# Three coarse synthesis products at half the columns in a bank of their own, added while the image is evicted, and a new order of steps

**Trace summary.** The page is one execution under the profiler, slowest core; times in us unless marked ns, Lnnn a source line. Parts: engine busy times, 40 slices in busy tenths (PEclk is TensorE's granted clock), DMA queues, the critical chain, the costliest instruction groups (busy, mean ns, idle before and its releaser), DMA issues.

```text
span 1923.7 us, 49050 instructions
## 1 busy us (share of the span) xinstructions
PE 1743.9 (91%) x16742; PEld 1286.5 (67%) x16742; DVE 1448.5 (75%) x4932; ACT 1350.2 (70%) x3808; POOL 1153.0 (60%) x1291
## 2 busy tenths in 40 slices
PE   1755899999999999999999999999999999999975
PEld 1733577677777777777776767777777777776753
DVE  1371687787888888788887888888888888888774
ACT  0112677788777777777788777777777788877763
POOL 0007667666667776667766667766677666666600
PEclk7867999999999999999999999999999999999997
DMA  9402211222222222212222222222122222222200
GB/s 227 159 4 52 54 42 48 62 54 57 57 56 56 62 62 62 53 47 56 62 54 57 56 54 59 62 62 60 47 50 61 57 58 56 55 55 54 56 12 12
DMA packets 98074, 113.75 MB, mean 59 GB/s; under 512 B 22721, under 2 KB 60066, under 8 KB 97570
## 3 DMA queue, kind: packets, MB, share of 16 engines
q1 hardware_dynamic: 97826, 110.61, 22.5%
HBM read 26.62 MB, written 8.42 MB: 18 GB/s over the span
## 4 chain that ended last, share of the span: by engine, by line
PE 48%; DVE 27%; POOL 7%; ACT 6%; issue 6%; SPq 4%; DMA 3%; DVEq 0%; POOLq 0%; ACTq 0%
PE bank L688 24%; PE bank L794 5%; DVE arena L1202 4%; DVE ptr_l L1210 3%; PE bank L783 3%; PE bank L781 3%; DVE arena L1321 3%; PE bank L928 3%; DMA rot<-rq 2%; DVE es L1359 2%; ACT arena L503 2%; PE bank L805 2%; POOL arena L460 2%; POOL rot L456 2%; DVE th L1343 2%
## 5 line engine op out<-in xcount | busy, mean ns | idle before, releaser
L503 ACT ACTIVATE arena<-arena,nm 128x129 f32<-128x129 f32 (+1 forms) x1024 | 456.7, 452 | 142.5 <-DVE nm L1202 139.4
L452 POOL TENSOR_TENSOR arena<-rq,cos 128x256 f32<-128x256 f32 (+1 forms) x384 | 343.4, 908 | 278.3 <-ACT rq L494 278.3
L456 POOL TENSOR_TENSOR rot<-rot,sin 128x512 f32<-128x512 f32 x256 | 324.9, 1269 | 192.2 <-DMA rot<-rq 192.2
L1210 DVE TENSOR_TENSOR ptr_l<-bank,ptr_h 128x384 f16<-128x384 f32 x512 | 279.6, 551 | 178.3 <-ACT ptr_h L513 178.3
L688 PE MATMUL bank<-xt_h,weights 128*128 128x256 f16 x2048 | 382.3, 275 | 12.4 <-ACT rq L494 9.1
L1202 DVE CUSTOM_DVE_ANT_0 arena<-bank,bias 128x129 f32<-128x129 f32 (+1 forms) x1024 | 315.4, 352 | 64.3 <-PE bank L783 49.7
L460 POOL TENSOR_TENSOR arena<-arena,rot 128x256 f32<-128x256 f32 (+1 forms) x384 | 331.5, 877 | 37.3 <-POOL rot L456 0.9
L494 ACT ACTIVATE rq<-bank,bqk 128x256 f32<-128x256 f32 x512 | 214.6, 472 | 168.3 <-PE bank L688 138.5
L688 PE MATMUL bank<-xt_l,weights 128*128 128x256 f16 x1024 | 281.3, 275 | 0.0
L513 ACT ACTIVATE ptr_h<-bank 128x384 f16<-128x384 f32 x512 | 248.3, 485 | 23.9 <-PE bank L794 18.2
L794 PE MATMUL bank<-eye,arena 128*128 128x128 f32 x1536 | 260.0, 282 | 1.7 <-DVE ptr_l L1210 1.5
(11 more groups left out here) (186 smaller groups left out, 3210.4 us busy)
## 6 DMA issues: line engine op xcount, KB each, us to landing
rot<-rq SPq DMA_DIRECT2D x1024, 64.0 KB, 2.0
arena<-in_x SPq DMA_DIRECT2D x4, 2048.0 KB, 18.2
xin<-in_x SPq DMA_DIRECT2D x32, 256.0 KB, 3.1
hr<-hr SPq DMA_DIRECT2D x32, 256.0 KB, 2.4
out<-h SPq DMA_DIRECT2D x64, 128.0 KB, 1.9
arena<-in_L_attn_w_qkv SPq DMA_DIRECT2D x2, 1536.0 KB, 6.5
arena<-in_L_attn_w_out SPq DMA_DIRECT2D x1, 1024.0 KB, 9.9
arena<-in_L_ffn_w_gate SPq DMA_DIRECT2D x1, 1024.0 KB, 6.3
```

Of the source, the lines that this page charges most:

```text
L452: ins = pool.tensor_tensor(dst, rq[:, g % 2, :, cols], cos[:, cols].unsqueeze(1).broadcast_to([P, 2, cols.stop - cols.start]), ALU.mult)
L456: pool.tensor_tensor(r, r, sin[:, :].unsqueeze(1).broadcast_to([P, 2, SIDE]), ALU.mult).then_inc(t2_ready, 1)
L503: act.activation(cols, cols, ACT.Exp, bias=nm[:, t, h:h + 1], scale=-1.0, accum_out=rs[:, t, h:h + 1]).then_inc(e_done, 1)
L1210: tt(ptr_l[:, h % PTR_RING], pt_bank[u % 2][:, 0:3 * P].rearrange("p (b n) -> p b n", b=3), ptr_h[:, h % PTR_RING], ALU.subtract).then_inc ...
```

**Timings so far.**

- median of three executions: 1929.69 us (1925.01 to 1931.16)
- the profiled execution: 1925.48 us, its span 1923.7 us
- TensorE (PE) busy: 1743.9 us, 91% of the span
- VectorE (DVE) busy: 1448.5 us, 75%
- ScalarE (ACT) busy: 1350.2 us, 70%
- GpSimd (POOL) busy: 1153.0 us, 60%
- share of the last chain: PE 48%, DVE 27%, POOL 7%, ACT 6%, issue 6%

**Reference program.**

```python
rec = cur * aw[:, :, None]
for (h, v, d), (Wd, bd) in zip(reversed(details), det_params):
    flat = jnp.stack([h, v, d], axis=1).reshape(B, -1)
    w = jax.nn.softmax(flat @ Wd + bd, axis=-1)
    rec = _idwt2(rec, h * w[:, 0, None, None], v * w[:, 1, None, None], d * w[:, 2, None, None])
...
h = jnp.concatenate([cls, h], axis=1)
h = h + attn(layernorm(h))
h = h + ffn(layernorm(h))      # down(act_quant(silu(gate) * up)), all weights ternary
```

**Modification.** The synthesis is cut in two. `synthesise` is now the one fine product (512 columns, `b_bank`). A new piece `coarse` makes the three coarse products at 256 columns, accumulated in the first half of `u_bank`; ScalarE copies them to a new tile `pair_sum` (`coarse_out`), and the eviction of the image moves from ScalarE to VectorE, which adds `b_bank` and `pair_sum`, each of whose columns it reads twice. `rinv` gets a second buffer. The lists of all five engines are put in a new order; the lists also start at another point of the loop, so that many pieces have another index and the same place. Of the three long lists the part around the change is shown, the lists of SyncE and GpSimd are shown whole.

```diff
--- before.py
+++ after.py
@@ -138,6 +138,7 @@
         s1 = sb("s1", [P, T, 128])
         s2 = sb("s2", [P, T, 64])
         s3 = sb("s3", [P, T, 32])
+        pair_sum = sb("pair_sum", [P, T, 128])
         op_now = sb("op_now", [P, OPS, BLOCK])
         rowop = sb("rowop", [P, OPS, P])
         blocks = sb("blocks", [P, 4, BLOCK])
@@ -160,7 +161,7 @@
 
         nm = sb("nm", [P, T, HEADS])
         rs = sb("rs", [P, T, HEADS])
-        rinv = sb("rinv", [P, T, 4])
+        rinv = sb("rinv", [P, 2, T, 4])
         ptr_h = sb("ptr_h", [P, 2, 3, P], F16)
         ptr_l = sb("ptr_l", [P, 2, 3, P], F16)
         ao = sb("ao", [P, 2, T, 4 * DH])
@@ -239,6 +240,7 @@
         prep, prep_done = sem("prep"), sem("prep_done")
 
         x_in, rowop_ready, syn_ready = sem("x_in"), sem("rowop_ready"), sem("syn_ready")
+        coarse_ready, coarse_out_done = sem("coarse_ready"), sem("coarse_out_done")
         var_ready, rstd_ready, h_ready, hr_ready = sem("var_ready"), sem("rstd_ready"), sem("h_ready"), sem("hr_ready")
         hr_moved, xn_ready, chain_a = sem("hr_moved"), sem("xn_ready"), sem("chain_a")
 
@@ -381,18 +383,18 @@
                     sp.dma_start(out[s - 2, 1 + t * P:1 + (t + 1) * P, :], h2[:, hp, t, :]).then_inc(out_done[hp], 16)
 
             def step(s):
-                rotate(s - 1, 6)
-                load(s + 1)
+                rotate(s, 2)
                 store(s - 3, 1)
-                rotate(s - 1, 7)
-                rotate(s, 0)
-                rotate(s, 1)
-                rotate(s, 2)
                 rotate(s, 3)
                 rotate(s, 4)
+                load(s + 2)
+                move(s)
+                rotate(s, 5)
+                rotate(s, 6)
                 store(s - 2, 0)
-                rotate(s, 5)
-                move(s - 1)
+                rotate(s, 7)
+                rotate(s + 1, 0)
+                rotate(s + 1, 1)
 
             for s in range(-4, IMAGES + 6):
                 step(s)
@@ -418,6 +420,7 @@
                     pool.wait_ge(ops_ready, 1)
                 else:
                     pool.wait_ge(syn_ready, a)
+                    pool.wait_ge(coarse_ready, a)
                 pool.tensor_copy(op_now[:, :, :], ops[:, bass.ds(a, 1), :, :].rearrange("p a o r -> p (a o) r")).then_inc(coeffs, 1)
                 pool.wait_ge(x_in, 16 * (a + 1))
                 pool.tensor_tensor(s1[:, :, :], xin[:, :, 0::2], xin[:, :, 1::2], ALU.add).then_inc(coeffs, 1)
@@ -471,18 +474,18 @@
 
             pool.wait_ge(prep_done, 1)
             def step(s):
-                row_operators(s + 1)
-                rotate(s, 0)
-                add_bias(s)
-                rotate(s, 1)
-                rotate(s, 2)
-                rotate(s, 3)
-                token_rstd(s - 1)
                 rotate(s, 4)
                 image_rstd(s + 1)
                 rotate(s, 5)
                 rotate(s, 6)
                 rotate(s, 7)
+                row_operators(s + 2)
+                rotate(s + 1, 0)
+                add_bias(s + 1)
+                rotate(s + 1, 1)
+                rotate(s + 1, 2)
+                token_rstd(s)
+                rotate(s + 1, 3)
 
             for s in range(-4, IMAGES + 6):
                 step(s)
@@ -561,13 +564,13 @@
                 act.wait_ge(v_ready, 4 * b + v + 1)
                 act.activation(vh[b % 2][:, v // 2, (v % 2) * 512:(v % 2 + 1) * 512], b_bank[:, :], ACT.Copy, scale=1.0 / WSCALE).then_inc(vh_done, 1)
 
-            def image_out(a):
+            def coarse_out(a):
                 if not image(a):
                     return
-                act.wait_ge(syn_ready, a + 1)
+                act.wait_ge(coarse_ready, a + 1)
                 if a:
-                    act.wait_ge(hr_ready, a)
-                act.activation(hh[:, :, :], b_bank[:, :].rearrange("p (t n) -> p t n", t=T), ACT.Copy).then_inc(h_ready, 1)
+                    act.wait_ge(h_ready, a)
+                act.activation(pair_sum[:, :, :].rearrange("p t n -> p (t n)"), u_bank[:, 0:SIDE], ACT.Copy).then_inc(coarse_out_done, 1)
 
             def round_tokens(e):
                 if not block(e):
@@ -615,66 +618,66 @@
...
-                to_rotate(s, 4)
-                exps(s - 1, 8)
-                weights_hi(s - 1, 5)
-                round_tokens(s - 1)
-                weights_hi(s - 1, 6)
-                image_out(s + 1)
-                tokens_out(s - 1)
-                attended_hi(s - 1, 0)
...
+                weights_hi(s, 5)
+                coarse_out(s + 2)
+                to_rotate(s + 1, 4)
+                round_tokens(s)
+                tokens_out(s)
+                weights_hi(s, 6)
+                tanh(s, 0)
+                attended_hi(s, 0)
+                to_rotate(s + 1, 5)
...
@@ -840,12 +843,20 @@
                 if a:
                     pe.wait_ge(rq_ready, 8 * (a - 1) + BEFORE_SYN)
                 pe.wait_ge(rowop_ready, a + 1)
-                for o, (src, n) in enumerate(((xin, 256), (s1, 128), (s2, 64), (s3, 32))):
+                pe.matmul(b_bank[:, :], rowop[:, 0, :], xin[:, :, :].rearrange("p t n -> p (t n)"), start=True, stop=True).then_inc(syn_ready, 1)
+
+            def coarse(a):
+                if not image(a):
+                    return
+                if a >= 3:
+                    pe.wait_ge(out_ready, 2 * a - 5)
+                pe.wait_ge(rowop_ready, a + 1)
+                for o, (src, n) in enumerate(((s1, 128), (s2, 64), (s3, 32))):
                     rhs = src[:, :, :].rearrange("p t n -> p (t n)")
                     if o > 0:
-                        rhs = rhs.unsqueeze(2).broadcast_to([P, T * n, SIDE // n])
-                    ins = pe.matmul(b_bank[:, :], rowop[:, o, :], rhs, start=o == 0, stop=o == OPS - 1)
-                ins.then_inc(syn_ready, 1)
+                        rhs = rhs.unsqueeze(2).broadcast_to([P, T * n, 128 // n])
+                    ins = pe.matmul(u_bank[:, 0:SIDE], rowop[:, o + 1, :], rhs, start=o == 0, stop=o == 2)
+                ins.then_inc(coarse_ready, 1)
 
             def project(b, g):
                 if not image(b):
@@ -881,6 +892,8 @@
                     return
                 if e:
                     pe.wait_ge(out_ready, 2 * e - 1)
+                if image(e + 2):
+                    pe.wait_ge(coarse_out_done, e + 3)
                 pe.wait_ge(xq_ready, e + 1)
                 for kc in range(KC):
                     for t in range(T):
@@ -938,76 +951,77 @@
...
-                attention_out(s - 1, 0)
-                out_transposes(s - 2, 3)
-                values(s - 1, 1)
-                project(s, 3)
-                transposes(s - 1, 3)
-                scores(s - 1, 3)
-                values(s - 1, 2)
-                transposes(s - 1, 4)
-                attention_out(s - 1, 1)
-                values(s - 1, 3)
-                attention_out(s - 1, 2)
-                project(s, 4)
-                transposes(s - 1, 5)
-                scores(s - 1, 4)
-                transposes(s - 1, 6)
-                values(s - 1, 4)
-                synthesise(s + 1)
-                turn_tokens(s - 1)
-                scores(s - 1, 5)
-                out_transposes(s - 1, 0)
-                transposes(s - 1, 7)
-                values(s - 1, 5)
-                project(s, 5)
-                gate_up(s - 1, 0)
-                transposes(s - 1, 8)
-                values(s - 1, 6)
-                project(s, 6)
-                transposes(s - 1, 9)
-                values(s - 1, 7)
-                gate_up(s - 1, 1)
-                project(s, 7)
-                scores(s - 1, 6)
-                transposes(s - 1, 10)
-                project_v(s, 0)
-                out_transposes(s - 1, 1)
-                values(s - 1, 8)
-                values(s - 1, 9)
-                gate_up(s - 1, 2)
...
+                attention_out(s, 0)
+                values(s, 2)
+                values(s, 3)
+                attention_out(s, 1)
+                transposes(s, 4)
+                attention_out(s, 2)
+                project(s + 1, 3)
+                coarse(s + 2)
+                transposes(s, 5)
+                project(s + 1, 4)
+                transposes(s, 6)
+                scores(s, 4)
+                synthesise(s + 2)
+                turn_tokens(s)
+                out_transposes(s, 0)
+                values(s, 4)
+                values(s, 5)
+                gate_up(s, 0)
+                project(s + 1, 5)
+                transposes(s, 7)
+                values(s, 6)
+                gate_up(s, 1)
+                project(s + 1, 6)
+                transposes(s, 8)
+                scores(s, 5)
+                values(s, 7)
+                project(s + 1, 7)
+                gate_up(s, 2)
...
@@ -1221,7 +1235,9 @@
                 if not image(c):
                     return
                 dve.wait_ge(e_done, 32 * c + 8 * g + 8)
-                dve.reciprocal(rinv[:, :, :], rs[:, :, 4 * g:4 * g + 4]).then_inc(rinv_ready, 1)
```

(250 more changed lines are left out.)

19 lines of the change are left out of this document (removed).

**Estimate beforehand.** TensorE was taken to bound the steady loop; 1.3 us saved per image, less some 0.4 us returning as waiting, gave 0.9 us per image, about 29 us in all. Forecast 1901 us, range 1878 to 1924 us.

**After the run.** Faster: a run takes 2.4% less time than it did.

| | before | after |
|---|---|---|
| median of four executions | 1928.3 us (1925.01 to 1931.16) | 1882.4 us (1877.06 to 1886.03) |
| ratio | | 0.976, 95% interval 0.9731 to 0.9789 |
| profiled execution, its span | 1925.48 us, 1923.7 us | 1886.03 us, 1883.9 us |
| VectorE busy | 1448.5 us | 1503.2 us |

A forecast was written before the change was run, and what follows sets the result against it.

The forecast's parts named there:

- Time goes with columns, and a pass of 256 columns takes 0.215 us: In the synthesis on TensorE: a coarse pass, 0.43 us from start to start before, should take 0.215 us at 256 columns.
- Six such passes save 41 us on the bounding engine, of which 0.4 us per image, 13 us, return as waiting: Six coarse passes on TensorE: 1.3 us saved per image, 41 us over 32 images; some 0.4 us per image returns as waiting.
- The new order shortens the tokens' chain by less than TensorE's way to it, so the wait there grows: After the synthesis: TensorE's work during the 7.4 us tokens' chain shrinks by 1.3 us; some 0.4 us returns as waiting.
- VectorE is not the limit, and its addition costs 0.69 us: VectorE's added 128x512 addition from PSUM costs 0.69 us, raising it from 42.6 to 43.3 us of 52.5 per image.
- The way to the other side: TensorE waits 1.6 us more per image for tokens, image's addition and gates; about 1940 us; chance of slower 0.10.

**Why the prediction was right in sign and too small in size.**

The main cause of the measured 46 us: once the new lists have VectorE and ScalarE deliver the rounded tokens sooner, coarse products of the synthesis that are both narrower (256 columns, not 512) and made elsewhere (behind the fourth projection, not right in front of the fine product) bring TensorE there in time for them. With the new lists and the old synthesis the kernel took 1922.2 us, 5 us less than before. With the new lists and the split synthesis, but full columns right in front of the fine product, it took 1928.87 us and turned the tokens 8.05 us behind the residual. From there halving the columns gave 28.3 us, moving the products behind the fourth projection (and ScalarE's copy of them with it) 33.3 us, and both 46.5 us, with the tokens turned at 6.55 us. Either of the two does much of the work alone, and the other then adds only 13 or 18 us. (Beside the fine product the kernel with half columns has the copy ahead of the rounding, which it delays to 6.20 us; so 28.3 us is rather too little for the halving.) The difference of 1.50 us times 31 images is 46.5 us. That this fits so well is in part chance: the same product gives 24 us for full against half columns behind the fourth projection, where the medians are 13 us apart and the two traces 1 us. The turn of the tokens gives the direction and the rough size, and a remainder lies elsewhere in the image.

**Time goes with columns, and a pass of 256 columns takes 0.215 us.** Right: a pass now takes 0.22 us, where it took 0.43 us from start to start.

**Six such passes save 41 us on the bounding engine, of which 0.4 us per image, 13 us, return as waiting.** This is the term that was mis-sized. At the place where the kernel after has the products, the columns were worth 13 us by the medians (with 512 columns there it took 1895.55 us), 18 us by the ratios to before: 23 to 28 us of the 41 came back, not 13. In the same 525 us of the steady loop TensorE's busy time rose by 7.2 us with the full columns and its idle time fell by the same, 4.5 us of it because it then no longer waited for the tokens.

**The new order shortens the tokens' chain by less than TensorE's way to it, so the wait there grows.** Wrong in sign. Rounding starts 5.31 us behind the residual and not 6.30 us. The prediction had one reason for a shorter chain: VectorE has no scores (and no reciprocals) left between the residual and the scales. The larger one it had not: the scales need a small result of GpSimd, and in the new list of GpSimd that is ready 3.40 us behind the residual in the typical image and not 4.91 us. An estimate from one image of each kernel gives this some 0.7 us and VectorE's pieces 0.4 us (without them VectorE would have gone on at 4.91 us and not at 5.28 us). TensorE's wait for the tokens went down, from 9.1 to 4.5 us over ten images, where the sum had it rise by some 4 us.

**The other bank, and the place that it allows, had no term in the sum.** At full columns it was worth 33.3 us, and at half columns 18 us, less than that by an estimate in which ScalarE's copy is out of the way. The projections and the fine product go through one bank, and in the new lists TensorE waits 0.6 us for ScalarE to empty it after the fourth projection, unless it has something else to do. Coarse products in another bank fill that time. The other bank by itself bought nothing: with the products in it, at full columns and beside the fine product, the kernel took 1928.87 us, 6.7 us more than with the old synthesis in the new lists. The missing term and the mis-sized one worked against each other, so the forecast of 1901 us missed by 19 us and not by more. That is luck.

**VectorE is not the limit, and its addition costs 0.69 us.** The price was right (0.69 us), the conclusion only in part: a new wait of 0.96 us per image for VectorE's low part of the values had no term either. Ahead of it VectorE normalises the next image, and the new list puts this beside GpSimd's long multiplications: the two operations took a median of 0.86 us each, where they had 0.40 us. Moved to where GpSimd has mostly short operations, they took 0.41 us, and the kernel 1862.73 us. So up to 20 us were lost there.

**The way to the other side: the new order makes TensorE wait longer, and the kernel ends near 1940 us.** It did not come; the danger lay in the old order: the split synthesis in the old lists took 1964.9 us. There the cut turned wholly into waiting, and behind eight of ten pauses, now 2.24 us long in the mean, TensorE's clock fell as well. The lower clock makes up nearly all of the 37 us by an estimate from the trace.

Left open: how the gain splits exactly between place and columns, as each run that moved the coarse products moved ScalarE's copy of them too, and no run had half columns beside the fine product with the copy behind the rounding; where in the image the rest of the 33.3 us lies; and why the lists reach the first residual 6.9 us sooner.

**What to carry to other kernels.**

A saving on the busiest engine is worth what stands between it and the next result it must wait for. Read from one period of the timeline when that result is ready and when the engine arrives; shorten both, or the cut becomes a wait. Work that need not share a bank with its neighbours can be made in another one, in the time in which the shared bank is emptied; here that or halving the work gave 28 to 33 us alone, the second of them only 13 to 18 us more, and the other bank without the better place nothing. After a reordering, compare the duration of each operation with that before: one that has doubled is beside something new.

**What the runs showed of the hardware.**

- Behind pauses of 2.07 to 2.84 us the clock fell, in eight cases of ten. In the split synthesis with the old lists, TensorE stood idle 2.08 us ahead of the tokens; the granted clock in the 4.5 us behind had a mean of 0.62, between the levels of 2.4 GHz (1.00) and 1.2 GHz, and three fp32 transposes took 0.85 us, not 0.49 us. Two pauses of 2.07 and 2.08 us in the same 525 us left it at 1.00, and so did pauses of up to 1.5 us in the kernel before and 1.6 us in the kernel after. The Trainium skill, "TensorE: Matmul & The Clock Gate", section "HAM oscillation", describes a loop whose waits lower the clock in every turn. This case agrees in kind, in eight turns of ten.
- A VectorE operation took twice as long beside a working GpSimd. A 128x256 fp32 `tensor_scalar` from SBUF to SBUF took 0.40 us (402 to 410 ns between 640 and 1240 us of before) where GpSimd stood idle, and a median of 0.86 us (411 to 1546 ns in the same stretch of after) beside GpSimd's multiplications. In 22 of these 24 operations the end lies 0.15 us behind the end of a GpSimd operation. The pair of one image ended 0.15 us behind the end of the GpSimd operation beside it:

```profile
904.34 1.69 DVE L1361 TENSOR_SCALAR xn<-hh,mv,rstd 128x256 f32<-128x256 f32 x2
...
904.48 1.40 POOL L459 TENSOR_TENSOR rot<-rot,sin 128x512 f32<-128x512 f32 x1
```

  The Trainium skill, "SBUF — State Buffer", section "SBUF: two separate sides", says that the two engines share one pair of ports, which the one that starts first holds for its whole instruction; on VectorE's side it says so of operations in a mode that uses both of its port pairs. The ends 0.15 us behind GpSimd's agree with being held up until then, though 0.15 us is less than the 0.40 us that the operation takes alone. GpSimd's own operation, which began 0.14 us behind VectorE's first one here, was stretched too, from 1.27 to 1.40 us.
